# A transformer block with a mixture of experts on one Trainium2 core: the second expert layer as three fp32r products

## The chip, the cores and the metric

The kernel runs on one core of one Trainium2 chip. The metric is the device time of one execution in microseconds (us), lower is better; the figure for a kernel is the median of its runs. The engines are named as the profile names them: PE (TensorE matmul), PEld (its weight load), DVE (VectorE), ACT (ScalarE), POOL (GpSimd), SP (SyncE, which here only issues DMAs).

## What is computed

32 images of 224x224 are cut into 784 patches of 8x8 each, every patch is mapped to 64 values, 32 text tokens are appended (816 tokens), and one block of attention and one of experts follow. Cut to what matters here (all in float32):

```python
h = concat(patches(x) @ W.T + b, txt)                  # 32 x 816 x 64
h = h + attention(layernorm(h))                        # one head of 64
f = layernorm(h)
rh = relu(f @ router_w1 + router_b1)                   # 64 -> 32
top_w, top_i = top_k(softmax(rh @ router_w2 + router_b2), 2)   # of 6 experts
routing_weights = softmax(top_w)
h1 = relu(einsum('bsd,edh->bseh', f, expert_w1) + expert_b1)   # all 6 experts
h2 = relu(einsum('bseh,ehf->bsef', h1, expert_w2) + expert_b2)
expert_out = einsum('bsef,efo->bseo', h2, expert_w3) + expert_b3
h = h + sum(expert_out[top_i] * routing_weights)
```

## The kernel before, in words

Tokens lie in columns: an image's 816 tokens are two halves of 408 (`HALF`), stacked on the 128 partitions (features 0 to 63 of half 0 above those of half 1). All six experts are computed for every token, and the routing weights (zero for the experts not chosen) are multiplied in.

The work of an image is cut into stages with a lag in steps (`LAG`): X patches and embedding, E first norm and query, A scores and row maxima, B transposed scores and exponentials, P attention output and second norm, T router and the first chunks of the first expert layer, F the other chunks, the second and third layer, R the sum and the store. A step runs each stage once, for different images, so after 7 filling steps all stages are in flight; steps 7 to 31 are steady (25 of them), and 7 draining steps follow. Per engine the body of a step is written out as a list of calls, `steady` for the steady ones and `fill_0` to `fill_6`, `drain_0` to `drain_6` for the others. Engines run their lists strictly in order, and are tied together by semaphores. Six PSUM banks (`work`) are handed out by tables (`STEADY_USES`, `FILLING_USES`, `DRAINING_USES`): each entry names a stage, a use and a bank, in the order in which PE fills them. A use may start when the bank's use before it has been drained (`drained[bank]`), and a reader waits for the count of filled banks (`filled`).

The expert part runs in 6 chunks per image (`CHUNKS`): chunk c is half c % 2 and expert pair c // 2, two experts of 64 side by side on 128 partitions.

- `hidden1` (L1156, through `on_row_tiles`, L1110): first layer for both halves of a pair. It uses matmuls of fp32r type (float32 read at reduced precision) on pairs of row tiles: each half contracts over its own 64 rows of the array. Weights and data are split into a high part that fp32r holds exactly and a low rest, and three products are added up (`PASSES`: high x high, low weight x high data, high weight x low data).
- `relu1` (L1790, ACT): the relu from PSUM to `act1`, and it frees the bank. `act1` holds 4 chunks.
- `hidden2` (L1162): second layer, one f32 matmul per chunk, 128x128 weights (two experts on the diagonal) by 128x408. The profile records such an f32 matmul as two (two weight loads, two matmuls).
- `scale_chunk` (L2453, DVE): maximum with minus the bias, times the token's routing weight (`spread`), to `scaled`.
- `expert_out` (L1176): third layer, f32, onto `ps_moe`; `expert_bias` (L1169) starts that sum; `moe`, `back`, `add_moe` turn it to token rows and add it, and SP stores `result`.

The router (L1183) is the one place where three fp32r products already run on the full 128x128 array. Its DVE part, `read_logits` and `route` 1 to 24 (L2331, L2346), is a chain of small instructions, each waiting for the one before. `row_maximum` (14 a step), `low1`, `low2`, `shifted_low` (low parts of the norms and of the shifted query), `attn_rows`, `residual`, `add_bias`, `total` and `variance` are DVE's other work. `prepare` splits and merges weights once, in step 1.

```python
                    pe.matmul(bank[:, 0:HALF], w2[:, chunk(c)[1], :], act1[:, c % 4, :], start=True, stop=True
                              ).then_inc(filled, 1)
```

## Time and profile before

| | us |
|---|---|
| median of 3 runs | 1016.45 (1012.76 to 1019.58) |
| the profiled execution's own time | 1015.06 |
| its span in the profile | 1013.3 |
| PE busy | 958.0 (95%) |
| DVE busy | 796.5 (79%) |
| ACT busy | 524.7 (52%) |
| POOL busy | 384.1 (38%) |

The span is what the profile sees from the first instruction to the last; the execution's own time lies 1.8 us above it. Busy time is the union of an engine's instructions, so overlapped parts count once; the mean duration in a row is that of single instructions. A start-to-start distance in the timeline is what an instruction takes of its engine when the next one is ready.

### The profile page before, as it was taken

The numbers are of one execution on the slowest core, as the hardware profiler recorded it, in microseconds if no ns is written. First come the engines' busy times: TensorE is split into PE (matmuls) and PEld (weight loads), VectorE is DVE, ScalarE is ACT, GpSimd is POOL, SyncE is SP. The second block draws the span as 40 slices with busy tenths as digits, with TensorE's granted clock in tenths as the row PEclk, the third lists the DMA queues.
The fourth block names the chain that finished last, engine by engine and source line by source line (L and its number), as shares of the span: only waits on it lengthen the run. The fifth ranks groups of instructions, "written<-read, shape, count | busy, mean of one in ns | idle before, by whom it ended". The sixth has DMA issues, their size and how long they took to land.

```text
span 1013.3 us, 21376 instructions
## 1 busy us (share of the span) xinstructions
PE 958.0 (95%) x6490; PEld 604.1 (60%) x6490; DVE 796.5 (79%) x2216; ACT 524.7 (52%) x1217; POOL 384.1 (38%) x452
## 2 busy tenths in 40 slices
PE   2389999999999999999999999999999999999997
PEld 1356666666666656666666656666666666665543
DVE  0477888888888888888888878888888788887674
ACT  0046655555555556555555655555555655554542
POOL 2145544334443433444343344434334443441310
PEclk9999999999999999999999999999999999999999
DMA  2111023333321333332133333223333322222224
GB/s 29 17 18 14 12 53 59 68 68 66 66 48 36 59 68 68 66 67 55 28 59 68 69 66 65 50 34 58 69 68 68 64 51 34 50 60 62 66 71 115
DMA packets 158603, 56.01 MB, mean 55 GB/s; under 512 B 119964, under 2 KB 158493, under 8 KB 158493
## 3 DMA queue, kind: packets, MB, share of 16 engines
q1 hardware_dynamic: 155784, 54.37, 27.0%
q8 instruction: 56, 0.92, 0.4%
q10 hardware_dynamic: 2708, 0.28, 0.2%
q14 instruction: 55, 0.44, 0.2%
HBM read 47.27 MB, written 7.31 MB: 54 GB/s over the span
## 4 chain that ended last, share of the span: by engine, by line
PE 70%; DMA 12%; SPq 6%; DVE 6%; issue 3%; ACT 1%; POOL 0%; ACTq 0%; DVEq 0%; POOLq 0%
PE ps_attn L1151 14%; PE work L1126 13%; PE work L1166 11%; DMA spread<-share_rows 9%; PE work L1114 7%; PE ps_moe L1180 5%; PE work L1137 5%; SPq L871 3%; PE work L1262 3%; DMA share_rows<-exact_t 3%; PE work L1280 3%; DVE scaled L2462 2%; PE work L1305 2%; PE work L1219 2%; PE work L1251 1%
## 5 line engine op out<-in xcount | busy, mean ns | idle before, releaser
L1787 ACT ACTIVATE probs<-work 128x408 f32<-128x408 f32 (+1 forms) x448 | 210.1, 507 | 238.1 <-PE work L1126 237.9
L2439 DVE TENSOR_REDUCE row_max<-work 128x1 f32<-128x408 f32 (+1 forms) x448 | 243.5, 575 | 58.8 <-PE work L1137 55.1
L1151 PE MATMUL ps_attn<-probs,keys 128*64 128x408 f32 x896 | 190.5, 520 | 0.0
L968 POOL TENSOR_TENSOR max_diag<-ident,minus_max 128x512 fp32r<-128x512 f32 (+2 forms) x96 | 61.0, 637 | 292.5 <-DVE minus_max L2450 292.2
L1166 PE MATMUL work<-act,w 128*128 128x408 f32 x384 | 165.0, 529 | 0.7 <-ACT act L1800 0.7
L2462 DVE SCALAR_TENSOR_TENSOR scaled<-work,minus_b,spread 128x408 f32<-128x408 f32 x192 | 121.2, 636 | 21.6 <-PE work L1166 5.7
L938 POOL TENSOR_TENSOR rstd<-var,minus_half 102x8 f32<-102x8 f32 x64 | 104.8, 1637 | 72.1 <-DVE var L2327 72.1
L1800 ACT ACTIVATE act<-work 128x408 f32<-128x408 f32 x192 | 95.6, 514 | 59.0 <-PE work L1114 55.2
L1137 PE MATMUL work<-x_hi,query_hi 64*128 64x408 f32 x448 | 92.4, 413 | 10.7 <-DVE lg L2343 7.5
L926 POOL TENSOR_TENSOR mean<-total,one_of_d 102x8 f32<-102x8 f32 x64 | 13.0, 204 | 215.7 <-DVE total L2318 215.7
L1151 PEld LDWEIGHTS ps_attn<-probs,keys 128*64 128x64 f32 x896 | 55.8, 135 | 62.9 <-issue 50.3
L1126 PE MATMUL work<-shifted_hi,x_hi 64*128 64x408 f32 x448 | 91.7, 404 | 0.9 <-ACT probs L1787 0.6
L1137 PEld LDWEIGHTS work<-x_hi,query_hi 64*128 64x128 f32 x448 | 43.5, 187 | 80.5 <-issue 35.2
L1180 PE MATMUL ps_moe<-scaled,w 128*64 128x408 f32 x384 | 86.5, 516 | 0.0
L1166 PEld LDWEIGHTS work<-act,w 128*128 128x128 f32 x384 | 64.7, 188 | 31.9 <-issue 24.1
L1126 PEld LDWEIGHTS work<-shifted_hi,x_hi 64*128 64x128 f32 x448 | 42.5, 184 | 60.9 <-issue 38.2
L1126 PE MATMUL work<-shifted_lo,x_hi 64*128 64x408 f32 x448 | 78.8, 345 | 0.0
L1126 PE MATMUL work<-shifted_hi,x_lo 64*128 64x408 f32 x448 | 78.2, 343 | 0.0
L944 POOL TENSOR_TENSOR xn<-xc,rstd 102x512 f32<-102x512 f32 x64 | 66.9, 1045 | 5.0
L928 POOL TENSOR_TENSOR xc<-h,mean 102x512 f32<-102x512 f32 x64 | 66.8, 1043 | 5.0
L931 POOL TENSOR_TENSOR sq<-xc 102x512 f32<-102x512 f32 x64 | 66.5, 1039 | 5.0
L2529 DVE TENSOR_TENSOR shifted_lo<-work,shifted_hi 64x408 fp32r<-64x408 f32 x64 | 37.1, 580 | 22.6 <-ACT shifted_hi L1892 21.4
(161 smaller groups left out, 1701.0 us busy)
## 6 DMA issues: line engine op xcount, KB each, us to landing
spread<-share_rows SPq DMA_DIRECT2D x128, 306.0 KB, 5.4
pixels<-in_x SPq DMA_DIRECT2D x882, 7.0 KB
out<-result SPq DMA_DIRECT2D x32, 196.0 KB
share_rows<-exact_t SPq DMA_DIRECT2D x64, 9.6 KB
h<-in_txt SPq DMA_DIRECT2D x32, 8.0 KB
out<-result SPq DMA_DIRECT2D x32, 8.0 KB
pixels<-in_x ACTq DMA_DIRECT2D x14, 7.0 KB
w<-in_L_ffn_expert_w SPq DMA_DIRECT2D x4, 48.0 KB
```

What stands on the lines that cost most here:

```text
L938: pool.tensor_tensor(rstd[:, :], var[:, :], minus_half[0:ROWS, :], ALU.pow).then_inc(step, 1)
L944: pool.tensor_tensor(normed, groups(xc[k][:, :]), wide(rstd[:, :]), ALU.mult).then_inc(step, 1)
L1114: mm = pe.matmul(banks[h][:, 0:HALF], w[a][rows, c:c + P], xs(b, h), start=(i == 0), stop=(stop and i == len(PASSES) - 1))
L1126: mm = pe.matmul(banks[h][:, 0:HALF], x1[a][rows, S.ring1("B"), tile], shifted[b][rows, S.side("B"), :], start=(i == 0), stop=(i == len(PA ...
L1137: mm = pe.matmul(banks[h][:, 0:HALF], query_hi[rows, S.side("A"), t * P:(t + 1) * P], x1[0][rows, S.ring1("A"), h * HALF:(h + 1) * HALF], ...
L1151: mm = pe.matmul(ps_attn[h * D:(h + 1) * D, 0:HALF], keys[:, S.side(stage), t, :], probs[:, t, h * HALF:(h + 1) * HALF], start=(t == 0), s ...
L1166: pe.matmul(bank[:, 0:HALF], w2[:, chunk(c)[1], :], act1[:, c % 4, :], start=True, stop=True).then_inc(filled, 1)
L1180: pe.matmul(ps_moe[h * D:(h + 1) * D, 0:HALF], w3[:, q, :], scaled[:, c, :], start=False, stop=(c >= CHUNKS - 2)).then_inc(chunks_done, 1)
L1787: act.activation(probs[0:n, t, h * HALF:(h + 1) * HALF], take_from(u)[0:n, 0:HALF], ACT.Exp, scale=SCALE).then_inc(drained[u.bank], 1)
L1800: act.activation(act1[:, c % 4, :], take_from(u)[:, 0:HALF], ACT.Relu).then_inc(drained[u.bank], 1)
L2439: dve.tensor_reduce(row_max[0:n, t, h:h + 1], work[u.bank][0:n, 0:HALF], AX.X, ALU.max).then_inc(drained[u.bank], 1)
L2462: dve.scalar_tensor_tensor(out=scaled[:, c, :], in0=work[u.bank][:, 0:HALF], scalar=minus_b2[:, q:q + 1], in1=spread[:, S.side("F"), c, :] ...
```

## The change

The second expert layer no longer runs as one f32 matmul per chunk but as three fp32r products of high and low parts on the same 128x128 array. Its weights are split once in `prepare` (two more DVE instructions). ACT's relu now writes the high part and no longer frees the bank; a new DVE instruction, `relu_low`, forms the low part (max(x, 0) minus the high part) and frees it, six per step. To make room in SBUF, `result` holds 2 images instead of 4. All written-out orders (PE, DVE, ACT, POOL) and the three tables of bank uses are replaced by new ones. The core of the diff:

```diff
@@ sbuf, semaphores @@
+        w2_parts = [sb("w2_hi", [P, PAIRS, P], F32R), sb("w2_lo", [P, PAIRS, P], F32R)]
-        act1 = sb("act1", [P, 4, HALF])
+        act1 = [sb("act1_hi", [P, 4, HALF], F32R), sb("act1_lo", [P, 4, HALF], F32R)]
-        result = sb("result", [ROWS, RING, G * D])
+        result = sb("result", [ROWS, 2, G * D])
-        stored = [sem(f"stored{k}") for k in range(RING)]
+        stored = [sem(f"stored{k}") for k in range(2)]
+        relu_high = {k: sem(f"relu_high_{k}") for k in ("T", "F")}
@@ tensor: hidden2 @@
-                    pe.matmul(bank[:, 0:HALF], w2[:, chunk(c)[1], :], act1[:, c % 4, :], start=True, stop=True
-                              ).then_inc(filled, 1)
+                    for i, (a, b) in enumerate(PASSES):
+                        mm = pe.matmul(bank[:, 0:HALF], w2_parts[a][:, chunk(c)[1], :], act1[b][:, c % 4, :],
+                                       start=(i == 0), stop=(i == len(PASSES) - 1))
+                    mm.then_inc(filled, 1)
@@ scalar: relu1 @@
-                    act.activation(act1[:, c % 4, :], take_from(u)[:, 0:HALF], ACT.Relu
-                                   ).then_inc(drained[u.bank], 1)
+                    act.activation(act1[0][:, c % 4, :], take_from(u)[:, 0:HALF], ACT.Relu
+                                   ).then_inc(relu_high[stage], 1)
@@ vector: prepare @@
+                prep(dve.tensor_copy(w2_parts[0][:, :, :], w2[:, :, :]))
+                dve.wait_ge(prep_copied, made)
+                prep(dve.tensor_tensor(w2_parts[1][:, :, :], w2[:, :, :], w2_parts[0][:, :, :].bitcast(F32),
+                                       ALU.subtract))
@@ vector @@
+            def relu_low(S, stage, c):
+                if S.runs(stage):
+                    u = use(S, "hidden1", c)
+                    dve.wait_ge(relu_high[stage], S.count(stage, 2, c + 1) if stage == "T" else S.count(stage, 4, c - 1))
+                    dve.scalar_tensor_tensor(out=act1[1][:, c % 4, :], in0=work[u.bank][:, 0:HALF], scalar=0.0,
+                                             in1=act1[0][:, c % 4, :].bitcast(F32), op0=ALU.max, op1=ALU.subtract
+                                             ).then_inc(drained[u.bank], 1)
@@ vector: add_moe @@
-                    k = S.ring("R")
+                    k = S.side("R")
-                    if S.has("R", RING):
-                        dve.wait_ge(stored[k], S.ring_dma("R", back=RING, each=2))
+                    if S.has("R", 2):
+                        dve.wait_ge(stored[k], 2 * 16 * (S.image("R") // 2))
@@ STEADY_USES (one of 15 tables of this kind) @@
-    ("B", ("scores_t", 0, 0), 0),
+    ("A", ("scores", 0, 0), 0),
```

What the new orders move, at three places. First, PE in the first third of a steady step, around hidden2 of chunks 0 and 1 (L1137 is scores, L1126 scores_t, L1180 expert_out, L1198 the logits, L1174 the expert bias; x2 are the two halves). Before:

```order
L1189 MATMUL work<-x_lo,router_w_hi 128x408
L1166 MATMUL work<-act,w 128x408
L1137 MATMUL work<-x_hi,query_hi 128x408 x2
L1180 MATMUL ps_moe<-scaled,w 64x408 x2
L1137 MATMUL work<-x_hi,query_hi 128x408 x2
L1126 MATMUL work<-shifted_hi,x_hi 128x408 x2
L1126 MATMUL work<-shifted_hi,x_lo 128x408 x2
L1126 MATMUL work<-shifted_lo,x_hi 128x408 x2
L1166 MATMUL work<-act,w 128x408
L1198 MATMUL work<-router,routed 102x24 x4
L1174 MATMUL ps_moe<-weights_t,b 128x408
```

Now (L1139 is scores, L1169 hidden2, L1202 the logits):

```order
L1139 MATMUL work<-x_hi,query_hi 128x408 x2
L1169 MATMUL work<-act_hi,w_hi 128x408
L1169 MATMUL work<-act_hi,w_lo 128x408
L1169 MATMUL work<-act_lo,w_hi 128x408
L1202 MATMUL work<-router,routed 102x24 x4
L1169 MATMUL work<-act_hi,w_hi 128x408
L1169 MATMUL work<-act_hi,w_lo 128x408
L1169 MATMUL work<-act_lo,w_hi 128x408
L1139 MATMUL work<-x_hi,query_hi 128x408 x2
```

Both hidden2 now stand together with the logits between one piece of row-tiled work and the next; the lone scores between hidden2 and expert_out is gone from there.

Second, PE from the end of one steady step into the next (L1151 attend, L1240 keys_turned). Before, with the end of the step not shown:

```order
L1151 MATMUL ps_attn<-probs,keys 64x408 x4
L1126 MATMUL work<-shifted_hi,x_hi 128x408 x2
L1126 MATMUL work<-shifted_hi,x_lo 128x408 x2
L1126 MATMUL work<-shifted_lo,x_hi 128x408 x2
L1137 MATMUL work<-x_hi,query_hi 128x408 x2
L1240 MATMUL work<-eye_pair,x_hi 128x64 x2
```

Now (L1273 turns the second norm, L1211 the routing weights, L1153 is attend, L1184 expert_out, L1139 scores, L1244 keys_turned):

```order
L1273 MATMUL work<-ident,xn 128x102 x4
L1211 MATMUL work<-ident,wts_pair 128x102 x4
L1153 MATMUL ps_attn<-probs,keys 64x408 x6
L1184 MATMUL ps_moe<-scaled,w 64x408 x2
L1139 MATMUL work<-x_hi,query_hi 128x408 x4
L1244 MATMUL work<-eye_pair,x_hi 128x64 x2
```

attend of tile 4, 5 and 6 and expert_out of chunks 4 and 5 now run without a break, scores 0 and 1 stand together, and scores_t 0 has moved behind the router.

Third, DVE from the end of a steady step into the next (the routing steps write wts_pair and wts_hi; x_lo of L2310 is low2). Before:

```order
L2397 TENSOR_TENSOR wsum<-chosen,share 102x96
L2403 TENSOR_TENSOR wts_pair<-wsum 102x8x6
L2405 CAST wts_hi<-wts_pair 102x48
L2407 COPY wts_pair<-wts_hi 102x8x2x6
L2409 TENSOR_TENSOR wts_pair<-wts_pair,wts_hi 102x8x2x6
L2529 TENSOR_TENSOR shifted_lo<-work,shifted_hi 64x408
L2462 SCALAR_TENSOR_TENSOR scaled<-work,minus_b,spread 128x408
L2507 TENSOR_TENSOR result<-work,h 102x512
L2301 SCALAR_TENSOR_TENSOR x_lo<-work,x_hi 128x408
L2310 SCALAR_TENSOR_TENSOR x_lo<-work,x_hi 128x408
L2529 TENSOR_TENSOR shifted_lo<-work,shifted_hi 64x408
L2318 TENSOR_REDUCE total<-h 102x8
```

Now (L2479 is relu_low, here of stage T's chunks 0 and 1):

```order
L2405 TENSOR_TENSOR wsum<-chosen,share 102x96
L2411 TENSOR_TENSOR wts_pair<-wsum 102x8x6
L2479 SCALAR_TENSOR_TENSOR act_lo<-work,act_hi 128x408
L2413 CAST wts_hi<-wts_pair 102x48
L2415 COPY wts_pair<-wts_hi 102x8x2x6
L2417 TENSOR_TENSOR wts_pair<-wts_pair,wts_hi 102x8x2x6
L2470 SCALAR_TENSOR_TENSOR scaled<-work,minus_b,spread 128x408
L2545 TENSOR_TENSOR shifted_lo<-work,shifted_hi 64x408
L2318 SCALAR_TENSOR_TENSOR x_lo<-work,x_hi 128x408
L2545 TENSOR_TENSOR shifted_lo<-work,shifted_hi 64x408
L2479 SCALAR_TENSOR_TENSOR act_lo<-work,act_hi 128x408
L2326 TENSOR_REDUCE total<-h 102x8
```

add_moe and the second low1 have moved ahead in the step; a low part of the relu stands inside the routing chain and another at the very end.

## Rows read from the trace of the kernel before

**Rows 1.** The page: busy time of the engines, and the group of hidden2.

```profile
PE 958.0 (95%) x6490; PEld 604.1 (60%) x6490; DVE 796.5 (79%) x2216; ACT 524.7 (52%) x1217; POOL 384.1 (38%) x452
L1166 PE MATMUL work<-act,w 128*128 128x408 f32 x384 | 165.0, 529 | 0.7 <-ACT act L1800 0.7
```

**Rows 2.** Windows: length, then busy PE, PEld, DVE, ACT, POOL; clock, DMA.

```profile
240.00:770.00 530.00, 524.64 (x3642) 334.76 (x3640) 442.32 (x1225) 294.82 (x687) 212.41 (x234) 1.00 0.30 59
```

**Rows 3.** 240 to 770 us: group of L2310, then named waits (us, times, longest).

```profile
L2310 DVE SCALAR_TENSOR_TENSOR x_lo<-work,x_hi 128x408 fp32r<-128x408 f32 x18 | 10.5, 582 | 12.6 <-ACT x_hi L1861 12.6
DVE row_max L2439 <- PE work L1137: 32.4, 35, 1.4
DVE shifted_lo L2529 <- ACT shifted_hi L1892: 13.3, 18, 0.8
DVE x_lo L2310 <- ACT x_hi L1861: 12.6, 18, 0.7
PE work L1137 <- DVE lg L2343: 4.5, 10, 1.2
```

**Rows 4.** PE timeline: start us, length us, line, operation, number merged.

```profile
508.41 0.43 PE L1189 MATMUL work<-x_hi,router_w_hi 128*128 128x408 f32 x1
508.68 0.35 PE L1189 MATMUL work<-x_hi,router_w_lo 128*128 128x408 f32 x1
508.87 0.35 PE L1189 MATMUL work<-x_lo,router_w_hi 128*128 128x408 f32 x1
509.06 0.85 PE L1166 MATMUL work<-act,w 128*128 128x408 f32 x2
...
518.12 0.35 PE L1126 MATMUL work<-shifted_lo,x_hi 64*128 64x408 f32 x2
518.40 0.95 PE L1166 MATMUL work<-act,w 128*128 128x408 f32 x2
519.28 0.45 PE L1126 MATMUL work<-shifted_hi,x_hi 64*128 64x408 f32 x2
519.57 0.35 PE L1126 MATMUL work<-shifted_hi,x_lo 64*128 64x408 f32 x2
...
529.29 0.85 PE L1166 MATMUL work<-act,w 128*128 128x408 f32 x2
529.97 0.52 PE L1280 MATMUL work<-ident,xn 102*128 102x102 f32 x4
```

**Rows 5.** DVE timeline of the same step.

```profile
510.48 2.25 DVE L2439 TENSOR_REDUCE row_max<-work 128x1 f32<-128x408 f32 x4
...
514.76 0.20 DVE L2360 TENSOR_REDUCE best<-lg 102x8 f32<-102x48 f32 x1
514.88 0.68 DVE L2497 TENSOR_TENSOR h<-attn,h 102x512 f32<-102x512 f32 x1
...
516.85 0.57 DVE L2439 TENSOR_REDUCE row_max<-work 128x1 f32<-128x408 f32 x1
517.34 0.68 DVE L2318 TENSOR_REDUCE total<-h 102x8 f32<-102x512 f32 x1
...
520.66 0.20 DVE L2360 TENSOR_REDUCE best<-lg_rest 102x8 f32<-102x48 f32 x1
520.90 0.21 DVE L2362 TENSOR_TENSOR tie<-lg_rest,best 102x48 f32<-102x48 f32 x1
...
523.48 0.53 DVE L2301 SCALAR_TENSOR_TENSOR x_lo<-work,x_hi 128x408 fp32r<-128x408 f32 x1
523.92 0.24 DVE L2387 SCALAR_TENSOR_TENSOR gap<-expo,expo_inv 102x8 f32<-102x8 f32 x1
```

**Rows 6.** The start: a wait of PE, and DVE's timeline in prepare.

```profile
PE ps_moe L1091 <- DVE first_w_lo L2268: 4.0, 1, 4.0
...
29.60 0.56 DVE L2268 TENSOR_TENSOR first_w_lo<-ps_attn,first_w_hi 128x384 fp32r<-128x384 f32 x1
```

**Rows 7.** Chain that ended last: its longest piece at the end.

```profile
998.14 6.37 DMA spread<-share_rows
```

More of the change, by code:

```diff
@@ L71 @@
+    ("A", ("scores", 0, 1), 4),
+    ("A", ("scores", 1, 0), 2),
+    ("A", ("scores", 1, 1), 1),
+    ("A", ("keys", 0), 5),
+    ("A", ("keys", 1), 3),
+    ("P", ("attn", 0), 0),
+    ("P", ("attn", 1), 4),
+    ("T", ("router",), 2),
+    ("B", ("scores_t", 0, 0), 5),
+    ("B", ("scores_t", 0, 1), 3),
+    ("B", ("scores_t", 1, 0), 1),
     ("B", ("scores_t", 1, 1), 0),
+    ("A", ("scores", 2, 0), 4),
+    ("A", ("scores", 2, 1), 5),
+    ("F", ("hidden2", 0), 2),
+    ("T", ("logits",), 3),
@@ L81 @@
+    ("A", ("scores", 4, 1), 5),
+    ("A", ("scores", 5, 0), 4),
     ("A", ("scores", 5, 1), 2),
[L82 to L85 removed]
+    ("B", ("scores_t", 3, 0), 3),
     ("B", ("scores_t", 3, 1), 1),
[L87 to L93 removed]
@@ L110 @@
-    ("T", ("hidden1", 1), 1),
-    ("E", ("query", 0), 0),
-    ("E", ("query", 1), 2),
+    ("F", ("hidden1", 4), 0),
+    ("F", ("hidden1", 5), 5),
+    ("X", ("patches",), 4),
+    ("E", ("norm1", 0), 3),
+    ("F", ("hidden2", 2), 2),
+    ("F", ("hidden2", 3), 1),
+    ("X", ("embed",), 0),
+    ("F", ("hidden2", 4), 4),
+    ("E", ("norm1", 1), 5),
+    ("R", ("back",), 3),
+    ("B", ("scores_t", 4, 0), 2),
+    ("B", ("scores_t", 4, 1), 1),
+    ("B", ("scores_t", 5, 0), 0),
+    ("B", ("scores_t", 5, 1), 4),
@@ new lines @@
+        ("B", ("scores_t", 0, 0), 5),
+        ("B", ("scores_t", 0, 1), 4),
+        ("A", ("scores", 1, 0), 1),
+        ("A", ("scores", 1, 1), 3),
+        ("T", ("router",), 0),
+        ("B", ("scores_t", 1, 0), 2),
+        ("B", ("scores_t", 1, 1), 5),
+        ("F", ("hidden1", 2), 4),
+        ("F", ("hidden1", 3), 1),
+        ("T", ("logits",), 3),
+        ("F", ("hidden2", 0), 0),
+        ("P", ("attn", 0), 2),
+        ("P", ("attn", 1), 5),
+        ("B", ("scores_t", 2, 0), 4),
@@ new lines @@
+        ("A", ("shifted", 0), 5),
+        ("A", ("shifted", 1), 3),
+        ("E", ("norm1", 1), 1),
+        ("T", ("hidden1", 0), 2),
+        ("T", ("hidden1", 1), 4),
+        ("T", ("weights",), 0),
+        ("R", ("back",), 5),
+        ("P", ("norm2",), 3),
+        ("E", ("query", 0), 2),
+        ("E", ("query", 1), 1),
+    ),
+    (
+        ("B", ("scores_t", 0, 0), 4),
+        ("B", ("scores_t", 0, 1), 0),
+        ("A", ("scores", 0, 0), 5),
+        ("A", ("scores", 0, 1), 3),
@@ L543 @@
+    (
+        ("R", ("back",), 2),
     ),
```

1697 lines of the change are left out of this document (845 added, 852 removed).

## Prediction, made before the changed kernel ran

> **What bounds the kernel now.** I read the page first. Its busy line [rows 1] shows PE at 95% of the span, DVE at 79%, ACT at 52%, POOL at 38%; the slices below it show one long steady stretch with a short start and a short end. Then the same by stretches [rows 2]: from 240 to 770 us PE is busy 524.6 of 530 us and DVE 442.3, at a granted clock of 1.00, so the clock takes no part. The group row of L2310, which runs once per image, counts 18 there [rows 3], so one step of the pipeline takes 530 / 18 = 29.44 us, with PE busy 29.15 and DVE 24.57 of them. There are 25 steady steps (7 to 31), 7 filling and 7 draining ones. Third, the waits of that stretch [rows 3]: PE waits 0.25 us a step by name (4.5 us in 18 steps), DVE 3.6 us (65 us; the three largest, shown, carry 58.3). PE sets the time; DVE has 4.87 idle us a step, of which 3.6 are waits and 1.25 are small gaps between dependent instructions. The page's group of the second layer, L1166, is the second largest on PE, 165.0 us [rows 1].
>
> **Part 1, the second layer's matmuls.** Today one f32 matmul of 128x128 by 128x408 is recorded as two. In the PE timeline the one that starts at 529.29 with full-array work on both sides is followed at 529.97 [rows 4]: 0.68 to 0.69 us each. The nearest row for the new form is the router, which already does the same three fp32r products at the same size: 508.41, 508.68, 508.87, and the next starts at 509.06 [rows 4]. That is 0.27 + 0.19 + 0.19, where the first carries some 0.085 because it follows f32 work. So the new form costs 3 x 0.185 = 0.555 us, 0.135 less than today, and 0.085 of that is lost where an f32 instruction stands ahead. In the steady step such entries go from 2 (router, logits) to 3 (router, hidden2 2 and 4). Per step: 6 x 0.135 - 0.085 = 0.73 us less. Bounds: from a loss of 0.12 each (all three products at the router's first spacing of 0.27, 0.81 us) to a gain of 0.18 each (3 x 0.17, half of the 0.34 that each of the two f32 records takes). I take the router's row, it is the same shape.
> The Trainium skill (FP8 and Floating Point Precision, TensorE Precision Notes) says that true FP32 takes four passes through the array, high and low parts of both sides. By that rule three products cost three quarters, 0.69 to 0.52 us, and the layer would save 1.0 us a step where the router's row gives 0.8; the row decides here.
>
> **Part 2, the new order on PE.** The timeline shows a price for going between matmuls on pairs of 64-row tiles (scores, scores_t, hidden1, query, keys) and full-array ones, whatever their type. Around the hidden2 at 518.40 [rows 4] the 64-row product ahead takes 0.28 instead of 0.185, hidden2 itself 0.88 instead of 0.69, the 64-row product behind 0.29 instead of 0.185: 0.095 + 0.19 + 0.105 = 0.39 us a round trip. It isn't the type: the router's last fp32r product goes over into an f32 hidden2 in 0.19 (508.87 to 509.06), both being full-array. Counting in the code of the steady step, the 64-row work stands in 9 blocks before and 7 after: scores 0 and 1 now stand together, the lone scores 1 is gone (first two places in the section on the change). Two fewer round trips: 0.78 us a step. Over the whole program the blocks go from 290 to 237, so 3 of the 53 saved lie outside the steady part. Bounds 0 (if the spacing is only queueing) to 2 x 0.39; I take all, as the same three numbers recur in every step.
> PE's work then is 29.44 - 0.25 - 0.73 - 0.78 = 27.7 us a step.
>
> **Part 3, the low parts on DVE.** Six new instructions a step, 128x408 from PSUM and SBUF to SBUF. The nearest row is L2310, the same operation with an add for the max: 582 ns [rows 3]. What they take of DVE is less when the next instruction is ready: L2301, its twin of the first norm, at 523.48 is followed at 523.92 [rows 5], 0.44 us. So 6 x 0.44 = 2.7 to 6 x 0.58 = 3.5 us more; middle 3.0. Against it, a routing step followed by its own successor takes 0.24 us (520.66 to 520.90), but followed by an independent instruction only 0.12 (514.76 to 514.88, [rows 5]). In the new DVE order 10 routing steps stand directly ahead of their successor instead of 14: 4 x 0.12 = 0.5 us less. DVE's need goes from 24.57 + 1.25 = 25.8 to 25.8 + 3.0 - 0.5 = 28.3 us a step, bounds 28.0 to 29.3, and the lower end is soft downwards: of today's duration some is itself the effect of waiting for PE, since a row_max that is ready spaces at 0.49 (516.85 to 517.34) and four in a row fed by PE at 0.56 (2.25 us at 510.48, all [rows 5]). With 14 row maxima a step that is up to 1.0 us that need not be there. So between 27.2 and 29.3; I take 27.9.
>
> **Part 4, what is queued behind the new waits.** act_lo holds its PSUM bank until DVE has come by, where ACT freed it before. In the new order relu_low F2 stands behind total2, and hidden2(2) is some 5 us behind hidden1(F,1) on PE, so the relu on ACT and the low part fit. The closest is hidden2(4): about 3 us behind hidden1(F,2) (patches, norm1 0, two hidden2 at 0.555, embed), which must hold the relu of chunk 4 and two low parts (4 and the one ahead of it in the queue), tight if DVE is late. Row maxima, drains of attn, router and scale_chunk each free a bank that PE wants within half a us. With both engines at 27.7 and 27.9 of need, such places cannot all be free: PE idles where a bank comes late, DVE idles at the start of a step until scores 0 is there. I price this at 0.5 us a step over the larger need, from the named PE waits (0.25 now) doubled: a period of 28.4 us. The relief: shifted_low is wanted by scores_t(0), which stood right behind attend 5 and 6 and now stands behind router.
>
> **Part 5, the rest.** Two instructions in prepare (128x384 copy and subtract), by L2268 0.56 us each, on the chain that PE waits 4.0 us for at L1091 [rows 6]: +1 us (0 to 1.2). The ring of the result from 4 to 2 images: a store has two steps, 57 us, where a spread transfer of more bytes lands in 6.4 us [rows 7]: nothing. ACT does as many relus as before and POOL is not touched: nothing. In filling and draining steps PE saves 42 x 0.135 + 3 x 0.39 = 7 us less about 0.5 of entries, but the end hangs on the routing chain of the last image and its spread transfer, 998.14 for 6.37 us [rows 7], which does not shrink; I take half, 3 us.
>
> **The sum.** 25 x (29.44 - 28.4) = 26, plus 3, less 1 = 28 us. On the profiled execution's own 1015.06 us (span 1013.3, 1.8 around it) that gives 987; it lies 1.4 below the median of the three runs, 1016.45, from which I count: 1016.45 - 28 = 988 us. Its own range: period 27.9 to 28.9, 975 to 1001.
>
> **Rivals.** A measurement of this kernel can tell about 1% (10 us) from no change.
> 1. DVE never holds PE: period 27.7 + 0.25 = 27.95, 25 x 1.49 = 37, + 3 + 3 - 1: 974 us. For it: 3.6 us of DVE waits to fill. Against: in-order engines with 6 banks.
> 2. The lag eats it: the ACT-fed low parts at the step's end (shifted_lo waits 0.74, x_lo 0.70 a step [rows 3]) keep three quarters of their waits while DVE needs 28.0: period 28.0 + 1.1 = 29.1, 25 x 0.34 = 8, + 3 - 1: 1006 us, at the edge of no change.
> 3. DVE becomes the bound and the kernel is slower. If no new instruction overlaps its successor, DVE needs 24.57 + 1.25 + 3.5 = 29.3, and the ACT-fed waits at the step's end (shifted_lo, 0.74) stay, since they lie behind the last scores of the step: 30.05 us, 25 x 0.6 = 15 slower, no gain in the ends: 1031 us. It decides as soon as DVE's need with those waits passes 29.44. For it: PSUM drained by DVE gets more work, PE less. Against: 523.48 to 523.92, an overlap of 0.09 us.
> Of that overlap the Trainium skill (VectorE: DVE Perf Modes, Two Vector instructions with no wait between them) says that an instruction is held until all earlier ones have finished when its inputs or output start in another quadrant of partitions than the last ones in that memory; act_lo starts in quadrant 0 like most of its neighbours, so by this rule it overlaps except beside shifted_lo and routed_lo, and the trace's 0.44 us agrees.
> 4. The three products cost as much as the f32 form (0.81 each as bounded above): PE 27.7 + 1.5 = 29.2, 1010 us. Against: the router's second and third product at 0.19.
>
> **Chances.** Forecast 60%; rival 1 12%; rival 2 15%; rival 3 10%; rival 4 3%. Faster by over 1%: the forecast, rival 1 and a little of rival 2, 0.74; within 1%: 0.15; slower by over 1%: 0.11. The range leaves out rival 3 and the far side of rival 1: 968 to 1018.
>
> **What would show it.** Right: L1169 at 576 instructions, three products spaced 0.27/0.19/0.19; act_lo at 0.55 to 0.58 us a piece; a step near 28.4 us, PE busy about 27.8 to 28.0 of it and DVE over 93%; named waits of DVE below 1.5 us a step. Wrong: PE waiting over 1 us a step on act_lo, scaled or row_max (rivals 2 and 3), or hidden2 above 0.65 us (rival 4), or a round trip that doesn't come back as time.

## The result and the profile after

| | before | after |
|---|---|---|
| median of 4 runs on one chip, us | 1015.98 | 1056.41 (1050.44 to 1062.57) |
| ratio, 95% interval | | 1.040 (1.032 to 1.048) |
| the profiled execution, its span, us | 1015.06, 1013.3 | 1059.88, 1058.1 |
| period of a steady step, us | 29.46 | 30.74 |

The change made the kernel 40 us slower. The forecast was 988, with 968 to 1018 as range: wrong in sign, and outside the range.

The period in this table and below is measured from one copy by ACT, `exact_t`, which runs once per image: start of the 27th less start of the 3rd, over 24. In the ACT timeline of the kernel after these are the rows

```profile
189.20 0.51 ACT L1844 ACTIVATE exact_t<-work 128x408 f32<-128x408 f32 x1
...
926.89 0.51 ACT L1844 ACTIVATE exact_t<-work 128x408 f32<-128x408 f32 x1
```

so (926.89 - 189.20) / 24 = 30.74 us. Of the 44.8 us that the span grew, 24 x 1.28 = 31 come from there; the first `exact_t` starts 6 us later (128.1 against 122.1), 4.5 us lie between the first and the third, and 4 behind the 27th. Of the 6 us at the start not all is the change's: in the runs `e1_one_spread`, `e4_act_order` and `e6_filler` below, whose filling steps do the same work, the first `exact_t` starts at 123.7 to 123.8, and in `e11_after_loop_cut` at 128.2. So the same filling part comes out in two ways, 4.4 us apart; why is open.

From the page of the kernel after: busy time, the chain of waits by engine and by line, and the groups of the second layer's scaling and of the new low part:

```profile
PE 964.5 (91%) x6682; PEld 643.3 (61%) x6682; DVE 881.6 (83%) x2410; ACT 525.6 (50%) x1217; POOL 394.7 (37%) x452
...
PE 61%; DMA 19%; DVE 7%; SPq 6%; ACT 4%; issue 3%; POOL 0%; DVEq 0%; ACTq 0%; POOLq 0%
DMA spread<-share_rows 16%; PE ps_attn L1153 12%; PE work L1116 10%; PE work L1128 10%; PE work L1169 7%; PE ps_moe L1184 6%; SPq L873 4%; PE work L1139 3%; DMA share_rows<-exact_t 3%; PE work L1266 3%; PE work L1284 2%; DVE scaled L2470 2%; DVE row_max L2447 2%; PE work L1309 2%; PE work L1255 1%
...
L2470 DVE SCALAR_TENSOR_TENSOR scaled<-work,minus_b,spread 128x408 f32<-128x408 f32 x192 | 121.8, 637 | 44.7 <-DMA spread<-share_rows 27.6
L2479 DVE SCALAR_TENSOR_TENSOR act_lo<-work,act_hi 128x408 fp32r<-128x408 f32 x192 | 107.9, 577 | 9.0 <-ACT act_hi L1804 5.4
```

Against [rows 1], PE is busy 91% instead of 95%, and DVE is at 83%, so neither is full. The longest item of the chain is no engine's: it is the transfer of the routing weights to all partitions, `spread<-share_rows`, at 16%. The same line of the page of before reads:

```profile
PE 70%; DMA 12%; SPq 6%; DVE 6%; issue 3%; ACT 1%; POOL 0%; ACTq 0%; DVEq 0%; POOLq 0%
```

Both transfers of the routing weights and SP's issues were on that chain before the change too (18% with SPq), and the prediction did not read this line. The stretch from 240 to 770 us after (windows, columns as in [rows 2]) and its waits:

```profile
240.00:770.00 530.00, 501.81 (x3597) 338.93 (x3596) 468.90 (x1286) 282.36 (x658) 210.19 (x224) 0.98 0.28 56
```

```profile
PE work L1116 <- DVE scaled L2470: 22.2, 17, 1.9
...
DVE scaled L2470 <- DMA spread<-share_rows: 18.6, 16, 1.7
...
PE work L1128 <- DVE scaled L2470: 3.6, 17, 0.7
```

Read the second row first: in nearly every step (16 of some 17) DVE waits for the routing weights before it scales chunk 0, and PE then waits for a bank of the scaled chunks, (22.2 + 3.6) / 17.2 steps = 1.5 us a step, where the named waits of PE were 0.25. In the new steady table hidden2 of chunk 0 lies in bank 2 and of chunk 1 in bank 1; the next users of these banks are `scores_t` 2 (L1128) and the second half of `hidden1`(F, 1) (L1116), both right behind. In the old table the two lay in banks 5 and 1, whose next users were `scores` 3 and 4, further down the list.

Where the transfer's start comes from is shown by the chain of waits in one step (start us, length us, what), after:

```profile
500.92 6.29 DMA spread<-share_rows
...
507.30 0.65 DVE scaled L2470
...
508.08 0.83 PE work L1116 x6
...
522.01 1.96 PE work L1116 x18
...
524.54 0.57 PE work L1169 x3
...
525.13 0.51 ACT act_hi L1804
...
526.07 0.51 ACT shifted_hi L1896
...
526.60 0.52 ACT exact_t L1844
...
527.14 0.27 SPq L865
...
527.46 1.36 DMA share_rows<-exact_t
...
528.84 0.58 SPq L873
...
529.46 0.61 SPq L873
...
530.18 0.57 SPq L873
...
530.80 6.39 DMA spread<-share_rows
```

This is a loop that closes on itself once a step: routing weights landed, chunk scaled, bank free, PE through its list up to hidden2 5, the last relu on ACT (which needs the `act1` slot that hidden2 5 frees), then in ACT's order high2, shifted_high 1 and only now the copy of the routing weights, SP's issues, and the next transfer: 530.80 - 500.92 = 29.9 us with no slack in it. The same view before shows a loop as well, through another door:

```profile
507.08 5.64 DMA spread<-share_rows
...
512.76 0.64 DVE scaled L2462
...
531.15 0.61 DVE result L2507
531.77 0.33 SPq L853
...
532.93 1.64 DMA share_rows<-exact_t
```

There SP stands at the store of the result, which comes ahead of the routing weights in its list and waits for `add_moe` at the end of DVE's step; 532.93 less the same event one step earlier, 503.48, is 29.45 us.

The two chains compare piece by piece. From the start of the first transfer (`share_rows`) to the landing of the last it is 9.25 us before and 9.64 after (the last one took 5.64 and 6.29 us); from the landing to PE's first work on the chain 2.1 us (scaling and the logits) and 0.9 (scaling alone); on PE 15.7 and 17.0 us; from there to the next `share_rows` 2.4 us each (DVE and SP before, ACT and SP after). So the way that PE has to go inside the loop is 1.3 us longer in the new order, and the transfers are 0.4 us longer, against 1.2 us less on DVE.

The rest of the loss is a lower clock. Windows of three us (columns as in [rows 2]), after, and what PE does in them:

```profile
474.00:477.00 3.00, 1.02 (x10) 0.64 (x8) 1.84 (x5) 0.95 (x3) 0.00 (x0) 0.96 0.37 38
477.00:480.00 3.00, 3.00 (x14) 1.64 (x16) 2.70 (x8) 0.91 (x2) 1.71 (x3) 0.50 0.19 19
```

```profile
474.79 0.45 PE L1128 MATMUL work<-shifted_hi,x_hi 64*128 64x408 f32 x2 [0.68 <-DVE scaled L2470]
...
476.90 0.71 PE L1116 MATMUL work<-x_hi,first_w_hi 64*128 64x408 f32 x2 [1.30 <-DVE scaled L2470]
477.38 0.57 PE L1116 MATMUL work<-x_hi,first_w_lo 64*128 64x408 f32 x2
477.72 0.57 PE L1116 MATMUL work<-x_lo,first_w_hi 64*128 64x408 f32 x2
```

Behind the two waits for `scaled` PE gets the lower of its two levels (0.50: 1.2 of 2.4 GHz), and its products space at 0.34 us instead of 0.185. Ten of the 24 steps that the period is taken from have such a dip, each behind this wait (0.98 to 1.92 us long). The other steps have the wait as well (0.79 to 1.80 us) and no dip. From one `exact_t` to the next, steps without a dip take 29.6 to 30.7 us, 30.09 in the mean, and steps with one 31.3 to 32.3, 31.65 in the mean. Of the 1.28 us a step, 0.63 are thus the longer loop (30.09 against 29.46) and 0.65 the dips.

### The profile page after: what moved, and what is told of

It reads as the page before. It is cut to its first block, busy times and chain, and to the rows that moved or that the text cites. A ratio compares the mean times of both kernels' runs of the same rounds, so it can differ in the third digit from the quotient of the medians.

```text
span 1058.1 us, 21986 instructions
## 1 busy us (share of the span) xinstructions
PE 964.5 (91%) x6682; PEld 643.3 (61%) x6682; DVE 881.6 (83%) x2410; ACT 525.6 (50%) x1217; POOL 394.7 (37%) x452
## 4 chain that ended last, share of the span: by engine, by line
PE 61%; DMA 19%; DVE 7%; SPq 6%; ACT 4%; issue 3%; POOL 0%; DVEq 0%; ACTq 0%; POOLq 0%
DMA spread<-share_rows 16%; PE ps_attn L1153 12%; PE work L1116 10%; PE work L1128 10%; PE work L1169 7%; PE ps_moe L1184 6%; SPq L873 4%; PE work L1139 3%; DMA share_rows<-exact_t 3%; PE work L1266 3%; PE work L1284 2%; DVE scaled L2470 2%; DVE row_max L2447 2%; PE work L1309 2%; PE work L1255 1%
## 5 line engine op out<-in xcount | busy, mean ns | idle before, releaser
L2447 DVE TENSOR_REDUCE row_max<-work 128x1 f32<-128x408 f32 (+1 forms) x448 | 237.3, 573 | 37.2 <-PE work L1139 35.3
L1153 PE MATMUL ps_attn<-probs,keys 128*64 128x408 f32 x896 | 182.4, 529 | 0.0
L1804 ACT ACTIVATE act_hi<-work 128x408 fp32r<-128x408 f32 x192 | 91.1, 512 | 51.4 <-PE work L1116 47.4
L2479 DVE SCALAR_TENSOR_TENSOR act_lo<-work,act_hi 128x408 fp32r<-128x408 f32 x192 | 107.9, 577 | 9.0 <-ACT act_hi L1804 5.4
L1153 PEld LDWEIGHTS ps_attn<-probs,keys 128*64 128x64 f32 x896 | 60.0, 142 | 82.2 <-issue 76.3
L1128 PE MATMUL work<-shifted_hi,x_hi 64*128 64x408 f32 x448 | 97.5, 427 | 10.4 <-DVE scaled L2470 5.6
L1184 PE MATMUL ps_moe<-scaled,w 128*64 128x408 f32 x384 | 97.1, 577 | 2.9 <-DVE scaled L2470 2.9
L1139 PE MATMUL work<-x_hi,query_hi 64*128 64x408 f32 x448 | 92.4, 420 | 2.8 <-DVE row_max L2447 1.5
L1128 PEld LDWEIGHTS work<-shifted_hi,x_hi 64*128 64x128 f32 x448 | 44.3, 185 | 75.7 <-issue 72.8
L1128 PE MATMUL work<-shifted_lo,x_hi 64*128 64x408 f32 x448 | 80.6, 346 | 0.0
L1169 PE MATMUL work<-act_hi,w_hi 128*128 128x408 f32 x192 | 78.5, 409 | 2.2 <-DVE act_lo L2479 1.6
L1128 PE MATMUL work<-shifted_hi,x_lo 64*128 64x408 f32 x448 | 80.1, 345 | 0.0
L1139 PEld LDWEIGHTS work<-x_hi,query_hi 64*128 64x128 f32 x448 | 43.9, 192 | 59.5 <-issue 50.5
L946 POOL TENSOR_TENSOR xn<-xc,rstd 102x512 f32<-102x512 f32 x64 | 75.9, 1185 | 5.0
L1116 PE MATMUL work<-x_hi,first_w_hi 64*128 64x408 f32 x192 | 40.6, 410 | 33.3 <-DVE scaled L2470 32.8
L930 POOL TENSOR_TENSOR xc<-h,mean 102x512 f32<-102x512 f32 x64 | 66.8, 1044 | 5.0
```

What stands on the lines that cost most here:

```text
L1116: mm = pe.matmul(banks[h][:, 0:HALF], w[a][rows, c:c + P], xs(b, h), start=(i == 0), stop=(stop and i == len(PASSES) - 1))
L1128: mm = pe.matmul(banks[h][:, 0:HALF], x1[a][rows, S.ring1("B"), tile], shifted[b][rows, S.side("B"), :], start=(i == 0), stop=(i == len(PA ...
L1139: mm = pe.matmul(banks[h][:, 0:HALF], query_hi[rows, S.side("A"), t * P:(t + 1) * P], x1[0][rows, S.ring1("A"), h * HALF:(h + 1) * HALF], ...
L1153: mm = pe.matmul(ps_attn[h * D:(h + 1) * D, 0:HALF], keys[:, S.side(stage), t, :], probs[:, t, h * HALF:(h + 1) * HALF], start=(t == 0), s ...
L1169: mm = pe.matmul(bank[:, 0:HALF], w2_parts[a][:, chunk(c)[1], :], act1[b][:, c % 4, :], start=(i == 0), stop=(i == len(PASSES) - 1))
L1184: pe.matmul(ps_moe[h * D:(h + 1) * D, 0:HALF], w3[:, q, :], scaled[:, c, :], start=False, stop=(c >= CHUNKS - 2)).then_inc(chunks_done, 1)
```

## The experiments

Two theories stood first. A: the loop through the routing weights sets the period. B (rival 3 of the prediction): DVE with its six new instructions sets it. All ratios are to the kernel before on the same chip.

### Cutting the loop, in both kernels

The wait for the routing weights is taken away by other data: DVE uses the first image's routing weights for all images, later transfers run as before into the other side. The other images' weights are left out of the result.

```diff
-                            sp.dma_start(spread[j * D:(j + 1) * D, k, h:CHUNKS:2, :],
+                            sp.dma_start(spread[j * D:(j + 1) * D, min(S.image("T"), 1), h:CHUNKS:2, :],
...
-                    dve.wait_ge(spread_loaded[chunk(c)[0]], 32 * S.count("F", 1))
+                    dve.wait_ge(spread_loaded[chunk(c)[0]], 32)
...
-                                             scalar=minus_b2[:, q:q + 1], in1=spread[:, S.side("F"), c, :],
+                                             scalar=minus_b2[:, q:q + 1], in1=spread[:, 0, c, :],
```

In the changed kernel:

> The changed kernel, but every image is scaled with the routing weights of image 0 (so the weights of the others are left out of the result): all spread transfers still run, into a half of the buffer that nobody reads, and scale_chunk waits for the first one only. Theory L (loop): the changed kernel's period of about 30.4 us is a loop through the routing weights (weights turned on PE, exact_t on ACT, SP, two DMAs, scaled on DVE, its PSUM bank, hidden1 on PE). Then this cut frees the period down to 28.4 to 28.9 us and the time to 1000 to 1015 us. Theory D (the six low parts load DVE, which holds PE's banks): the wait for the spread only moved where DVE's lateness shows, the time stays above 1040 us. Theory C (clock): granted-clock dips follow the idle time of PE; they should go with the wait, clock 1.00.

In the kernel before:

> The kernel before with the same cut (routing weights of image 0 for all images). Theory L says that the kernel before ran just at the edge of the same loop (spread landed 512.72, scaled began 512.76): the cut gains little, 0 to 12 us (1004 to 1016). Theory D has nothing to say; if it falls by over 20 us, PE was never the bound before, and the prediction's first step fell too.

Measured: the changed kernel 1006.24 us (ratio 0.991, 0.987 to 0.994), the kernel before 1001.18 (0.986, 0.983 to 0.988). Windows, first after's, then before's:

```profile
240.00:770.00 530.00, 522.31 (x3810) 355.96 (x3806) 494.94 (x1350) 298.58 (x695) 224.77 (x239) 1.00 0.31 61
```

```profile
240.00:770.00 530.00, 529.16 (x3698) 340.62 (x3696) 447.86 (x1243) 298.55 (x694) 216.62 (x238) 1.00 0.32 61
```

The loop costs the changed kernel 50 us and the kernel before 15 (more than the 0 to 12 expected). About 2 us of either lie behind the last `exact_t`, where the cut also spares the last image its own transfer (19.4 and 19.35 us to the end of the span, 17.5 and 17.4 with the cut). Without it the clock stays at 1.00, and the periods are 28.97 and 29.0. This shows theory A for most of the loss: of the 40 us between the kernels, 35 are the loop with what it does to the clock. It also shows that the kernel before, once the loop is cut, has PE busy in 529 of 530 us. The changed kernel's time is in its expected range, its period a little above the 28.4 to 28.9.

### The low parts, alone

The third product reads the high part again and DVE forms no low part; ACT frees the bank as before. Left out is the low part of the first layer's output.

```diff
-                        mm = pe.matmul(bank[:, 0:HALF], w2_parts[a][:, chunk(c)[1], :], act1[b][:, c % 4, :],
+                        mm = pe.matmul(bank[:, 0:HALF], w2_parts[a][:, chunk(c)[1], :], act1[0][:, c % 4, :],
...
-                                   ).then_inc(relu_high[stage], 1)
+                                   ).then_inc(drained[u.bank], 1)
...
-                relu_low(S, "F", 2)
```

> The changed kernel without the six low parts: the third product of hidden2 reads the high part again (its low part is left out of the result), ACT frees the bank, DVE has six instructions less per step. Theory L: none of them lies on the loop, the period stays at 29.5 to 30.4 us, the time at 1035 to 1058. Theory D: DVE loses 6 x 0.5 = 3 us per step, the time falls below 1010 us.

With the loop cut as well (and the other images' weights left out with it):

> The changed kernel with both cuts: no low parts (third product reads the high part) and the routing weights of image 0 for all images. Nothing but PE can hold it then. By the prediction's terms PE needs 28.9 - 0.73 - 0.78 = 27.4 us per step: 965 to 978 us. If it comes out at 1000 or more, the terms for the matmul form or the round trips were wrong.

Measured: 1052.05 us (1.036, 1.033 to 1.039), so 4 us back of 40, although DVE's load in the window fell to the row's 425.72 us:

```profile
240.00:770.00 530.00, 504.61 (x3611) 341.56 (x3613) 425.72 (x1177) 283.33 (x661) 209.82 (x226) 0.97 0.29 57
```

The period stays at 30.77 us. Theory B falls as the cause. With the loop cut 997.66 us (0.983, 0.981 to 0.986), 8.6 below the kernel with low parts; that is what they cost when nothing hides them. Only 24 x 0.15 = 3.6 us of it are in the steady steps (period 28.82 against 28.97); the two profiled executions differ most in the last steps, 4 us behind the 27th `exact_t`. It missed the 965 to 978 expected, which led to the runs on the order below.

### The order on ACT

Only the end of ACT's steady list changes (the routing weights' copy no longer stands behind high2, and shifted_high 1 no longer behind the last relu), with one pair on DVE exchanged for the same reason. The result is complete.

```diff
                 shifted_high(S, 0)
-                relu1(S, "T", 1)
-                high2(S)
                 shifted_high(S, 1)
+                relu1(S, "T", 1)
                 weights_copy(S)
+                high2(S)
...
-                low2(S)
                 shifted_low(S, 1)
+                low2(S)
```

> The changed kernel with four calls of ACT's steady step in another order: shifted_high 1, relu1 T 1, weights_copy, high2 instead of relu1 T 1, high2, shifted_high 1, weights_copy, and low2 behind shifted_low 1 on DVE. Result complete. Theory L: exact_t starts 0.5 to 0.8 us earlier in each of 25 steps, 12 to 20 us less, 1036 to 1044 us. Theory D: no difference that can be measured, or slower by the later low2.

Measured: 1029.88 us (1.015, 1.011 to 1.018), 26.5 below the kernel after and 6 below the 1036 to 1044 expected, which had counted the earlier copy and not the clock. DVE's waits for the transfer fall from 18.6 us to

```profile
DVE scaled L2470 <- DMA spread<-share_rows: 2.5, 5, 0.9
```

and the clock in the window is 1.00. The period is 29.60. So an exchange of a few lines on ACT, which is half idle, and of one pair on DVE gives back two thirds of the loss.

Further along the same way: on PE the routing weights are turned ahead of norm2, and ACT copies them ahead of the last relu and of high2; on DVE low2 goes behind the last low part. Also complete.

```diff
-                norm2_turned(S)
                 weights_turned(S)
+                norm2_turned(S)
...
-                relu1(S, "T", 1)
-                high2(S)
                 shifted_high(S, 1)
                 weights_copy(S)
+                relu1(S, "T", 1)
+                high2(S)
```

> The changed kernel, complete, with the loop shortened further than in e4_act_order: PE turns the routing weights ahead of the second norm, ACT copies them ahead of the last relu and of high2, DVE takes the last relu_low ahead of low2. Theory L: exact_t another 0.5 to 0.7 us earlier; e4 had 29.60, the loop would be 29.0 and DVE's own need (28.97 with the loop cut) takes over: 1006 to 1018 us. Theory D: as e4, 1030 us.

Measured in 10 runs: 1022.04 us (1.004, 1.001 to 1.007), above its expected 1006 to 1018. In the profiled execution, the slowest of the ten (1028.27; the fastest took 1015.03), a typical step takes 29.0 us, as with the loop cut, but the mean is 29.38, since three steps of 31.0 to 31.5 us and several of 29.3 to 29.7 remain (6 waits for the transfer in the window, clock 0.99). Why these steps come is open.

### The clock, alone

Six matmuls of 104 columns on constants are put ahead of `hidden1`(F, 1), where PE waits. They change nothing else.

```diff
+            def filler(n):
+                for _ in range(n):
+                    pe.matmul(ps_attn[:, HALF:512], ones_r[:, :], ones_r[:, 0:512 - HALF], start=True, stop=True)
...
                 scores_t(S, 2)
+                filler(6)
                 hidden1(S, "F", 1)
```

> The changed kernel with six small fp32r matmuls (128x128 by 104 columns, into columns of the ps_attn bank that nothing reads) ahead of hidden1(F,1) in the steady step, where PE idles for some 1.2 us on the bank of scaled. They add about 1 us of PE work per step. Theory C (the dips of the granted clock to about 0.72 come from that idle time, and cost time of their own): the clock stays at 1.00 and the time falls by 5 to 20 us below the changed kernel's 1056. Without it (dips don't matter or don't come from there): the same to 10 us slower.

Measured: 1042.22 us (1.027, 1.024 to 1.029), 14 us below the kernel after with more work than it. The group of the six (18 steps) gives 15.7 / 18 = 0.87 us of added PE work a step:

```profile
L1160 PE MATMUL ps_attn<-ones_r 128*128 128x104 f32 x108 | 15.7, 281 | 0.0
```

Its window has clock 1.00, between the first and the 27th `exact_t` one dip is left where the kernel after has eleven, the period is 30.22, close to the 30.09 of the steps without a dip above, and the waits for the transfer are as long as ever:

```profile
240.00:770.00 530.00, 514.77 (x3746) 353.43 (x3743) 472.96 (x1289) 286.08 (x666) 212.27 (x226) 1.00 0.29 58
```

```profile
DVE scaled L2475 <- DMA spread<-share_rows: 19.2, 17, 1.7
```

So the dips are an effect of PE's idle time there, and they cost at least 14 us.

### The form of the second layer, and the order, each alone

The new orders and bank tables with the f32 second layer and no low parts, with the ACT order of the 1029.88 us kernel above; complete:

> The new orders and bank tables with the old form: hidden2 is one f32 matmul, ACT frees the bank, no low parts on DVE; and the four calls of ACT's steady step as in the run e4_act_order. Result complete. Theory L with PE's terms as predicted: PE needs 28.9 (the before kernel with the loop cut) less 0.78 for two round trips less, 28.1 us per step, DVE is relieved of 3 us: 985 to 1000 us, faster than before. Rival R (round trips between 64-row and full-array matmuls cost nothing by themselves): 1003 to 1018 us. If the loop still holds: 1015 to 1030.

Measured: 1033.02 us (1.018, 1.014 to 1.021), a miss of 33 to 48 us. The loop still holds: DVE waits 7.8 us for the transfer and PE 11.6 us for `scaled`. Between the landing and hidden2 5 lie four second-layer chunks, in f32 0.135 us longer each by the prediction's price. It told nothing of the order, so the loop was cut in it too (one spread, other images' weights left out, ACT's order as in the change, f32 form):

> The new orders and bank tables with hidden2 in the old f32 form, no low parts, and the routing weights of image 0 for all images. Against the kernel before with the loop cut (1001.2 us, 29.0) only the order differs. The prediction's term for two round trips less: 28.2 us a step, 975 to 985 us. Rival W (the new bank tables make PE wait in small pieces: with the fp32r form and both cuts the step took 28.82 instead of 27.4): 29.3 to 29.6 us a step, 1005 to 1018 us.

Measured in 10 runs: 1014.0 us (0.999, 0.997 to 1.001), as rival W had it. The same cut in the old order gave 1001.18, so the new orders and tables make the kernel 13 us slower: 29.31 instead of 29.0 us a step, where the prediction had 0.78 less, which is 7 us of the 13. Unlike what the expectation says, the two also differ in the two instructions more in `prepare` and in the ring of the result.

The old orders with the fp32r form, no low parts, one spread (both left out of the result as above):

> The old orders and bank tables, hidden2 as three fp32r products without low parts (the third reads the high part; ACT frees the bank), and the routing weights of image 0 for all images. Against the kernel before with the loop cut (1001.2 us, 29.0 us a step, PE 99.8% busy) only the form of hidden2 differs. The prediction's term: 0.73 us a step less, 28.3, 980 to 986 us. Rival W (PE doesn't get through more, since small waits for banks below 0.2 us that the list of waits leaves out take the gain): 28.7 or more, 993 to 1001 us.

Measured: 989.37 us (0.975, 0.971 to 0.978), period 28.62: between the forecast (980 to 986) and rival W (993 to 1001). The PE timeline shows the products at their predicted price (0.19 each) inside full-array work, 0.20 more where a 64-row product follows, and 0.10 more on the first where one stands ahead (L1204 is the logits, full-array):

```profile
500.52 0.35 PE L1171 MATMUL work<-act_hi,w_lo 128*128 128x408 f32 x1
500.71 0.35 PE L1171 MATMUL work<-act_hi,w_hi 128*128 128x408 f32 x1
501.10 0.45 PE L1141 MATMUL work<-x_hi,query_hi 64*128 64x408 f32 x2
...
503.25 0.45 PE L1171 MATMUL work<-act_hi,w_hi 128*128 128x408 f32 x1
503.54 0.35 PE L1171 MATMUL work<-act_hi,w_lo 128*128 128x408 f32 x1
503.72 0.35 PE L1171 MATMUL work<-act_hi,w_hi 128*128 128x408 f32 x1
503.94 0.53 PE L1204 MATMUL work<-router,routed 128*102 128x24 f32 x4
```

The form is worth 0.38 us a step here (29.0 to 28.62) and 0.49 in the new order (29.31 to 28.82), not 0.73. Part of the difference lies in these entries. The hidden2 at 503.25 takes 0.69 us to the start of the logits. The same one in f32 (kernel before, loop cut) starts at 506.21, with the logits at 506.89: 0.68. So behind a 64-row product the three products save nothing. Over the six hidden2 of a step, from the first start to the start of what follows, it is 4.60 us in f32 and 4.06 with three products: 0.54 saved, of which 0.38 reach the period.

What eats the fewer round trips of the new order is in its timelines (new orders, f32 form, one spread), of PE and, last row, of DVE:

```profile
513.23 0.37 PE L1130 MATMUL work<-shifted_lo,x_hi 64*128 64x408 f32 x2
513.70 0.45 PE L1118 MATMUL work<-x_hi,first_w_hi 64*128 64x408 f32 x2
513.96 0.38 PE L1118 MATMUL work<-x_hi,first_w_lo 64*128 64x408 f32 x2
...
512.91 0.64 DVE L2470 SCALAR_TENSOR_TENSOR scaled<-work,minus_b,spread 128x408 f32<-128x408 f32 x1
```

Within one kind of work the next product should start after 0.185 us; here it starts after 0.47, and the one behind it after 0.26. It is a wait for a bank, though none stands in the list of waits: DVE drains hidden2 of chunk 1 from bank 1 until 513.55, and `hidden1`(F, 1), which fills that bank next, starts at 513.70. In the run with neither low parts nor the loop this excess, entries into another kind of work left out, adds up to 1.5 us over a step. Of the 0.15 us by which the step with low parts is longer (28.97 against 28.82), all is in two such places: the products that follow after 0.42 and 0.57 us without low parts follow after 0.48 and 0.65 with them. By the prediction's terms 27.4 of work + 1.5 = 28.9 would meet the measured 28.82; but those terms take 0.73 for the form, and with the 0.54 that the rows of the old order give, the sum stays open by about 0.3.

The change put into the old orders, with the six low parts placed by hand:

> The change in the old order: three fp32r products and the six low parts, put into the orders and bank tables of the kernel before (each low part on DVE ahead of the first call whose PE work stands behind its hidden1). Result complete. Theory L: the loop's place is the old one (29.4 us per step or a little more, as DVE's last steps of the routing chain and of scaled come later by the low parts ahead of them): 1016 to 1045 us, less than the changed kernel. If the change of form by itself makes the slowdown: 1050 or more.

Measured: 1165.12 us (1.147, 1.144 to 1.150), far off. PE waits 28.4 us in the window for `act_lo` and 24.5 for `attn`, banks that this placement frees late. By its expectation, 1050 or more would mean that the form by itself makes the slowdown; the run above rules that out, as the form in the old orders is faster (989.37). It says that the place of a low part can decide more than its 0.58 us, and nothing on how good the old orders with well-placed low parts would be.

### A version that beats both

The loop of the kernel before runs through SP, where the result's store stands ahead of the routing weights. This run exchanges the two blocks in SP's list, in the kernel before, and nothing else. The result is complete.

```diff
-                if S.runs("R"):
-                    ...
-                    sp.dma_start(out[b, n:TOK].rearrange("(t r p) d -> r t (p d)", t=TT, p=2), done[SEEN:ROWS]
-                                 ).then_inc(stored[k], 16)
                 if S.runs("T"):
...
                                          ).then_inc(spread_loaded[h], 16)
+                if S.runs("R"):
+                    ...
```

> The kernel before with one edit on SP: in each step the routing weights' transfers are issued ahead of the store of the result instead of behind it. In the trace of before the store's wait and two issues (0.33 + 0.37 us in the chain) stand on the loop between exact_t and share_rows. Theory L: the loop is 0.4 to 0.5 us shorter and the period falls from 29.46 to PE's 29.0 (the kernel before with the loop cut gave 29.0, 1001 us): 1002 to 1008 us. Rival (PE was the bound of the kernel before, the loop only beside it): 1013 to 1018 us.

Measured in 10 runs: 1008.86 us (0.994, 0.992 to 0.996), 6 us below the kernel before, a little above the 1002 to 1008 expected and clear of the rival. Its period is 29.08, and the page's chain no longer has the transfer in its steady part:

```profile
PE 89%; DMA 3%; SPq 3%; DVE 2%; issue 1%; ACT 1%; POOL 0%; ACTq 0%; DVEq 0%; POOLq 0%
```

### The sum of the parts

The parts are taken in one order, and in another they could share the time out otherwise. The runs come from several chips, on which the kernel before took 1015.3 to 1016.2 us, so a difference here is good to about 1 us.

| step | us | difference |
|---|---|---|
| before | 1016.0 | |
| loop cut | 1001.2 | -14.8 |
| fp32r form (with `prepare` and the ring of 2), old orders | 989.4 | -11.8 |
| new orders and bank tables, all engines | 997.7 | +8.3 |
| low parts on DVE | 1006.2 | +8.6 |
| loop back in: the kernel after | 1056.4 | +50.2 |

## Why the prediction was wrong

- *What bounds the kernel now.* This is the step that failed: "PE sets the time". Busy 95% and a named wait of 0.25 us a step were read as one bound. There were two, 0.45 us apart: PE's work (29.0 us with the loop cut) and the loop through the routing weights (29.45). So removing the loop was worth 0.45 us a step, and nothing that only shortens PE outside the loop could pass 29.45. The chain of waits was on the page, with 12% DMA and 6% SP issue; of it only the last transfer was read [rows 7], as an end cost.
- *Part 5, the rest,* took "a spread transfer lands in 6.4 us" as harmless. The 6.3 us are right (6.29, 6.39), but they lie in a loop. Neither what stands ahead of the copy on ACT nor which banks stand behind `scaled` was compared between the orders; both moved for the worse, and the loop became 30.1 us (mean of the steps without a dip).
- *Part 4, what is queued behind the new waits,* looked for the place at `hidden2`(4) and the low parts. No named wait of PE for `act_lo` stands in the window of after; the wait that came is 1.5 us a step for `scaled`. The prediction had named such a wait as the sign of rivals 2 and 3, DVE being late; here DVE itself waited for the transfer. The priced 0.5 us a step was right in kind (banks come late) and a third of the size with the loop cut (1.5 us of excess in the run without low parts), and it was counted from named waits, which hide those of under 0.2 us.
- *Part 1, the second layer's matmuls.* The price of one is right, as the timeline of after shows:

```profile
513.61 0.43 PE L1169 MATMUL work<-act_hi,w_hi 128*128 128x408 f32 x1
513.88 0.35 PE L1169 MATMUL work<-act_hi,w_lo 128*128 128x408 f32 x1
514.06 0.35 PE L1169 MATMUL work<-act_lo,w_hi 128*128 128x408 f32 x1
514.25 0.35 PE L1169 MATMUL work<-act_hi,w_hi 128*128 128x408 f32 x1
```

  0.27, 0.18, 0.19, against the router's 0.27, 0.19, 0.19 [rows 4]. The term was over-sized: 0.73 us a step forecast, 0.38 to 0.49 measured. The 0.085 on the first product was put down to f32 work ahead of it; a 64-row product ahead costs it as much (503.25 to 503.54 is 0.29), and the gain of that hidden2 is nothing. With this the layer saves 0.54; where the rest goes was not found.
- *Part 2, the new order on PE.* -0.78 us a step forecast, +0.3 measured with f32, +0.2 with fp32r (the orders of all engines and the tables together). Going over to 64-row work does cost (500.71 to 501.10 above is 0.39 where a product alone takes 0.19), but the new bank tables bring short waits in other places, 1.5 us a step in all (measured with the fp32r form). The order can't be priced apart from its bank table.
- *Part 3, the low parts on DVE.* 582 ns forecast, 577 measured. DVE's need was put at 27.9: with the loop cut, period 28.97 less named waits of 1.08 a step is 27.9. Its place in the sum was under-rated: at a need 1 us below the period the low parts still cost 8.6 us, 0.15 us a step by two banks that DVE drains later and most of the rest outside the steady steps.
- *The rivals.* Rival 3 had the sign and, with 1031, the nearest time, but not the cause: with DVE's new work gone the kernel is still at 1052. Rivals 1, 2 and 4 didn't come. No rival held a loop through several engines and a transfer, nor a fall of the clock.
- *The clock*: that it "takes no part" was true of before (1.00, [rows 2]) and not of after. The Trainium skill (TensorE: Matmul & The Clock Gate, A second HAM failure mode: psum-queue depth-cycling) says that short idle spells of PE while it cycles through PSUM banks can let its clock swing between the two levels, and that throughput falls by what is paid between bursts. The traces agree: waits of 0.68 and 1.30 us for a bank stand ahead of the fall to 0.50 at 477 us, and with PE fed there the clock stays at 1.00 and 14 us come back.
- Open: the 6 us before the first `exact_t` (4.4 of them come and go from run to run) and the 8 us around the steady steps were not tested by themselves, nor the result's ring of 2; the run with it in the old orders (989.37) shows no harm.

## What to carry to other kernels

Read the chain of waits before the busy shares: a transfer or a queue that is on it in the steady part, with an engine at 95%, can be a second bound, and the distance between its recurrences is a period to be set beside the engine's. Whether it binds is shown by one edit that lets the reader use the first image's data; do that before anything is made faster. When orders are replaced, compare for each loop what stands ahead of its link on every in-order engine and which banks hang behind it, and price an order only together with its bank table.

## What the runs showed of the hardware that was not expected

- PE's granted clock fell to 0.50 for a stretch of 3 us (477 to 480) in a kernel that keeps PE busy 95% of the time around it (501.81 of 530 us), behind waits of 0.68 and 1.30 us. With 0.87 us more work a step ahead of the second wait the kernel ran 14 us faster.
- The first product behind a short bank wait is followed by the next after 0.26 us, not 0.185 (513.70 to 513.96), and the first full-array product behind a 64-row one after 0.29 (503.25 to 503.54). So such a wait costs about 0.08 us more than its own length.
- Behind a 64-row product three fp32r products of 128x128 by 128x408 take as long as one f32 matmul of that size (0.69 against 0.68 us); inside full-array work they take 0.56 against 0.69.
- From the start of the copy of the routing weights (`exact_t`, 526.60) to their landing (530.80 + 6.39) it is 10.6 us: one transfer of 6.4, one of 1.4, and three issues on SP in a row at 0.57 to 0.61 us each, for one image's weights.
